# Mean layers of a graph network: weights applied ahead of the gather, and the last chunk of a layer placed behind the first gather of the next

**Trace summary.** The page is one execution under the profiler, slowest core; times in us unless marked ns, Lnnn a source line. Parts: engine busy times, 40 slices in busy tenths (PEclk is TensorE's granted clock), DMA queues, the critical chain, the costliest instruction groups (busy, mean ns, idle before and its releaser), DMA issues. The chain is left out here.

```text
span 1770.8 us, 24953 instructions
## 1 busy us (share of the span) xinstructions
PE 1477.6 (83%) x8597; PEld 1006.8 (57%) x8597; DVE 746.4 (42%) x1615; ACT 638.7 (36%) x1029; POOL 151.2 (9%) x194
## 2 busy tenths in 40 slices
PE   2858887999997518898527599999999999986999
PEld 2548886888886505566326444454445454573445
DVE  8588863444444336776268321121112021232111
ACT  0449993434333217655237411221122001042222
POOL 1100000000001340000252400000000000020000
PEclk9958887999998559999858799999999999967999
DMA  7013448333310243440230466456545655110001
GB/s 186 12 36 125 132 130 174 78 77 76 76 20 1 67 142 130 141 141 21 65 77 1 106 142 126 87 101 130 128 86 99 132 107 105 18 33 3 20 15 38
DMA packets 131017, 149.80 MB, mean 85 GB/s; under 512 B 22968, under 2 KB 122376, under 8 KB 130182
## 3 DMA queue, kind: packets, MB, share of 16 engines
q1 hardware_dynamic: 122214, 138.15, 33.6%
q0 software_dynamic: 8736, 10.77, 2.2%
HBM read 114.96 MB, written 34.22 MB: 84 GB/s over the span
## 5 line engine op out<-in xcount | busy, mean ns | idle before, releaser
L1658 PE MATMUL pa<-a_chunk,parts 125*128 125x500 f16 (+1 forms) x2100 | 411.4, 356 | 11.6 <-issue 6.5
L1658 PEld LDWEIGHTS pa<-a_chunk,parts 125*128 125x128 f16 x2100 | 193.1, 98 | 223.2 <-issue 22.5
L912 PE MATMUL acc<-h,e 125*125 125x257 f32 x1250 | 276.0, 384 | 15.2 <-DVE e L890 15.2
L912 PEld LDWEIGHTS acc<-h,e 125*125 125x125 f32 x1250 | 237.2, 190 | 53.9 <-DVE e L890 15.9
L847 ACT ACTIVATE et<-s_part,t_bias 125x500 f32<-125x500 f32 (+1 forms) x175 | 113.2, 664 | 180.5 <-DVE e L890 166.8
L1790 DVE TENSOR_TENSOR rows_all<-pa,dinv_all 128x500 f32<-128x500 f32 (+1 forms) x42 | 26.2, 623 | 339.2 <-PE pa L1658 339.2
L890 DVE SCALAR_TENSOR_TENSOR e<-et,a_chunk 125x500 f32<-125x500 f32 (+1 forms) x175 | 106.6, 622 | 146.9 <-PE acc L912 131.0
L1725 ACT ACTIVATE rows_all<-rows_all 128x500 f16<-128x500 f32 (+1 forms) x42 | 24.2, 575 | 397.7 <-DVE rows_all L1790 397.7
L667 ACT ACTIVATE ai<-count 125x500 f16<-125x500 f32 (+1 forms) x175 | 107.1, 761 | 30.3 <-PE count L708 29.8
L1245 PE MATMUL pye<-w2p,hmp 128*128 128x256 f16 (+1 forms) x768 | 92.2, 284 | 22.9 <-DVE hmp L1336 14.8
L1245 PEld LDWEIGHTS pye<-w2p,hmp 128*128 128x128 f16 (+1 forms) x768 | 79.7, 110 | 35.3 <-issue 22.3
(11 more groups left out here) (373 smaller groups left out, 1939.8 us busy)
## 6 DMA issues: line engine op xcount, KB each, us to landing
a_chunk<-AT_dram SPq DMA_DIRECT2D x23, 2734.4 KB
AT_dram<-at SPq DMA_DIRECT2D x25, 683.6 KB
w<-in_L_ffn_w SPq DMA_DIRECT2D x16, 1024.0 KB, 8.4
a_chunk<-AT_dram SPq DMA_DIRECT2D x23, 317.4 KB
buf_dram<-zeros SPq DMA_DIRECT2D x4, 1024.0 KB, 15.2
xe<-buf_dram SPq DMA_DIRECT2D x8, 512.0 KB, 8.9
ybuf_dram<-yo POOLq DMA_DIRECT2D x24, 128.0 KB, 5.3
X<-in_x SPq DMA_DIRECT2D x1, 2800.0 KB
```

What stands on the lines that cost most here:

```text
L912: mm = nc.tensor.matmul(acc[k][b][:], e[:, j % UN, b * B:(b + 1) * B], h1[:, j, :], start=(j == 0), stop=(j == NB - 1))
L1658: mm = t_.matmul(pa[ch.k][m][:, 0:ch.nb * B], parts[l % 2][:, q, j, m * P:(m + 1) * P], a_chunk[:, ch.k, j, 0:ch.nb * B], start=(q == 0 an ...
```

**Old kernel.**

| | us |
|---|---|
| Time before, median of 3 runs (lowest, highest) | 1766.88 (1764.49, 1772.28) |
| The profiled execution, its span | 1770.8 |
| PE busy, share of span | 1477.6, 83% |
| DVE busy, share of span | 746.4, 42% |
| ACT busy, share of span | 638.7, 36% |
| First stage of the mean network: first load to last h_t | 874.3 to 992.0 |
| Second stage: first load to last statistics | 994.4 to 1563.6 |
| First matmul of the gather of layers 1 and 2 | 1018.15, 1194.85 |

**Reference program.**

```python
def _L1_gnn_ref(x, W_in, b_in, W_agg, W_self, b_hid, W_out, b_out, edge_index):
    ...
    h = x @ W_in + b_in
    deg = jax.ops.segment_sum(jnp.ones_like(dst, dtype=h.dtype), dst, num_segments=n)
    deg = jnp.maximum(deg, 1.0)[:, None]
    for l in range(n_layers):          # 3 layers
        agg = jax.ops.segment_sum(h[src], dst, num_segments=n) / deg
        h = jax.nn.relu(agg @ W_agg[l] + h @ W_self[l] + b_hid[l])
    return h @ W_out + b_out
...
x = x + _L1_gnn_ref(_layernorm(x, axis=-1), ..., edge_index)
```

**Change tried.** In the first stage all seven weight matrices are loaded, bounded and split (before, six in the second stage, and `W_out` not at all), the broadcast of the inverse degrees `dinv` moves to the second stage behind the first chunk, and the rows that go into the gather are h times `W_agg[0]`, made from `h_t` in three float16 products. In the layers, what is gathered is already multiplied by `W_agg`: PE adds only the product with `W_self` (`own`), DVE puts the two together, and the rows for the next layer are h times the next `W_agg` (in the last layer times `W_out`) in three float16 products instead of transposes. The products of a layer's last chunk stand inside the first gather of the next layer. Cut to its core:

```diff
+                    for n, name in enumerate(("L1_gnn_W_agg", "L1_gnn_W_self")):
+                        for l in range(LAYERS):
+                            sp.dma_start(w_all[:, n * LAYERS + l], io[name][l].rearrange("(k p) f -> p k f", p=P)).then_inc(s_w32, 16)
+                    sp.dma_start(w_all[:, 2 * LAYERS], io["L1_gnn_W_out"].rearrange("(k p) f -> p k f", p=P)).then_inc(s_w32, 16)
                     sp.dma_start(b_out[:], bc(io["L1_gnn_b_out"], B, 0)).then_inc(s_ol, 16)
-                    sp.dma_start(dinv[:], bc(io["dinv_dram"], P, 0)).then_inc(s_dl, 16)
-                    sp.wait_ge(s_wl, 16)
                     sp.wait_ge(s_ol, 16)
-                    sp.wait_ge(s_dl, 16)
...
+                    for l in range(LAYERS + 1):
+                        dve.wait_ge(s_norm, 2 * (l // 2) + 2)
+                        v.tensor_reduce(w_bound[:, l:l + 1], norms[l], AX.X, ALU.max).then_inc(s_wb, 1)
+                    dve.wait_ge(s_wb, LAYERS + 1)
...
+                    n = 1
+                    for l in range(LAYERS):
+                        at = bound[:, l + 1:l + 2]
+                        v.tensor_scalar(at, w_bound[:, l:l + 1], bound[:, l:l + 1], b_sum[:, KD * (l + 1):KD * (l + 1) + 1],
+                                        ALU.mult, ALU.add).then_inc(s_sc, 1)
+                        dve.wait_ge(s_sc, n + 1)
...
+                    n = float16_scale(nc, dve, s_sc, n, h_scale[:], h_inv[:], bound[:])
+                    v.tensor_scalar(bias_s[:], bias[:, 0:KD], h_scale[:, 0:1], None, ALU.mult)
+                    v.tensor_tensor(inv[:], w_inv[:], h_inv[:], ALU.mult)
+                    v.tensor_tensor(to_h[:], w_scale[:, 0:LAYERS], h_scale[:, 0:LAYERS], ALU.mult).then_inc(s_sc, 1)
+                    dve.wait_ge(s_sc, n + 1)
+                    v.tensor_tensor(to_h[:], to_h[:], h_inv[:, 1:LAYERS + 1], ALU.mult)
...
-                    def biased(t, u, first):
-                        dve.wait_ge(s_pn, t + 1)
-                        if not first:
-                            dve.wait_ge(s_lo, t - UN + 1)
-                            dve.wait_ge(s_hi, t - UN + 1)
-                        v.tensor_tensor(hn[:, u, :], pn[u % 2][:], b_in[:], ALU.add).then_inc(s_hn, 1)
-
-                    def second_part(t, u, first):
+                    def rows_lo(t, u, first):
                         dve.wait_ge(s_hi, t + 1)
-                        v.scalar_tensor_tensor(parts[0][:, 1, t, :], hn[:, u, :], scale[0:B, 0, 0:1], parts[0][:, 0, t, :],
+                        v.scalar_tensor_tensor(parts0[:, 1, t, :], pn[u % 2][0:B, 0, :], to_rows[0:B, 0:1], parts0[:, 0, t, :],
...
-                    for t in range(NB + 2):
+                    weights_lo(0)
+                    for t in range(NB + 4):
                         g, u = divmod(t, UN)
-                        for lag, part in enumerate((out, biased, second_part)):
-                            if 0 <= t - lag < NB:
-                                part(t - lag, (t - lag) % UN, t - lag < UN)
+                        if t < NB:
+                            out(t, u, t < UN)
+                        if t >= 4:
...
+                    for i in range(1, 2 * LAYERS + 1):
+                        weights_lo(i)
...
+                    act.wait_ge(s_w32, 16 * (2 * LAYERS + 1))
+                    for i, (l, at) in enumerate(W_OF):
+                        if i >= 2:
+                            act.wait_ge(s_norm, W_OF[i - 2][0] + 1)
+                        nc.scalar.activation(w_abs[:, i % 2], w_all[:, at], ACT.Abs).then_inc(s_wabs, 1)
...
+                    act.wait_ge(s_sc, 14)
+                    weights_hi(0)
...
+                        if t >= 4:
+                            rows_hi(t - 4, (t - 4) % UN, t - 4 < UN)
...
+                    for i in range(1, 2 * LAYERS + 1):
+                        weights_hi(i)
...
+                    for i, (l, at) in enumerate(W_OF):
+                        pe.wait_ge(s_wabs, i + 1)
+                        first, last = i % 2 == 0, i % 2 == 1 or l == LAYERS
+                        for k in range(KD):
+                            mm = t_.matmul(norms[l], c["ones"][:], w_abs[:, i % 2, k, :], start=(first and k == 0), stop=(last and k == KD - 1))
+                        if last:
+                            mm.then_inc(s_norm, 1)
+                    pe.wait_ge(s_wb, LAYERS + 1)
...
-                            pe.wait_ge(s_hn, t - gap(u, 2) + 1)
                             pe.wait_ge(s_ft, 2 * (t - gap(u, 2)) + 1)
-                        for k in range(KD):
-                            mm = t_.matmul(pn[u % 2][:], norm.xt[:, u, k, :], w_in[:, k, :], start=(k == 0), stop=(k == KD - 1))
-                        mm.then_inc(s_pn, 1)
...
+                    def products(t, u, first):
+                        pe.wait_ge(s_ht, t + 1)
+                        if first and u == 0:
+                            pe.wait_ge(s_wlo, 1)
+                        if not first or u >= 2:
+                            pe.wait_ge(s_lo, t - gap(u, 2) + 1)
+                        for n, (a, b) in enumerate(PARTS):
+                            for k in range(KD):
+                                mm = t_.matmul(pn[u % 2][0:B, 0, :], h_t[:, a, k, bass.ds(t * B, B)], wp[:, 0, b, k, :],
+                                               start=(n == 0 and k == 0), stop=(n == 2 and k == KD - 1))
+                        mm.then_inc(s_pn, 1)
+                    staggered(pe, turn, body, skip, products)
...
-                        def step(ch, _):
+                        def step(ch, _, l=l):
                             if ch is None:
                                 return
                             sp.wait_ge(s_pa, C0 + 2 * (ch.g - 1))
-                            if ch.k == 1:
-                                sp.wait_ge(s_wlo, LAYERS)
-                            load(ch)
+                            split_dma(sp, a_chunk[:, ch.k, :, 0:ch.nb * B], at_v[:, :, ch.nodes()], s_chunk[ch.k])
+                            if l == 0 and isinstance(ch.c, int) and ch.c == 0:
+                                sp.dma_start(dinv[:], bc(io["dinv_dram"], P, 0)).then_inc(s_dl, 16)
                         layer(sp, l, step)
 
...
+                    def gather(l, ch, m, js, begin, end):
+                        for q in range(2):
+                            for j in js:
+                                mm = t_.matmul(pa[ch.k][m][:, 0:ch.nb * B], parts[l % 2][:, q, j, m * P:(m + 1) * P],
+                                               a_chunk[:, ch.k, j, 0:ch.nb * B], start=(begin and q == 0 and j == js[0]),
+                                               stop=(end and q == 1 and j == js[-1]))
+                        if end:
+                            mm.then_inc(s_pa, 1)
...
-                    def weights(l, ch):
+
+                    def own(l, ch):
+
                         w = ch.nb * B
-                        pe.wait_ge(s_alo, C0 + 2 * (ch.g + 1))
-                        pe.wait_ge(s_hs, C0 + 2 * ch.g)
-                        pe.wait_ge(s_wlo, l + 1)
+                        pe.wait_ge(s_z, C0 + 2 * ch.g)
                         if l:
                             pe.wait_ge(s_ht, C0 + ch.g - NC + 1)
                         for m in range(KD):
                             ms = slice(m * P, (m + 1) * P)
                             for n, (a, b) in enumerate(PARTS):
                                 for k in range(KD):
-                                    t_.matmul(pw[m][:, 0:w], wp[:, l, 0, a, k, ms], aggp[:, ch.k, b, k, 0:w], start=(n == 0 and k == 0), stop=False)
-                                for k in range(KD):
-                                    mm = t_.matmul(pw[m][:, 0:w], wp[:, l, 1, a, k, ms], h_t[:, b, k, ch.nodes()], start=False,
-                                                   stop=(n == 2 and k == KD - 1))
-                            mm.then_inc(s_pw, 1)
-
-                    def turn(l, ch):
-
-                        pe.wait_ge(s_hs, C0 + 2 * (ch.g + 1))
+                                    mm = t_.matmul(pw[m][:, 0:w], wp[:, LAYERS + l, a, k, ms], h_t[:, b, k, ch.nodes()],
+                                                   start=(n == 0 and k == 0), stop=(n == 2 and k == KD - 1))
+                        mm.then_inc(s_ps, 1)
+
+                    def products(l, ch):
+
+                        at = l + 1 if l < LAYERS - 1 else 2 * LAYERS
+                        pe.wait_ge(s_ht, C0 + ch.g + 1)
                         pe.wait_ge(s_lo, C0 + ch.before)
                         for b in range(ch.nb):
-                            bs = slice(b * B, (b + 1) * B)
-                            for m in range(KD):
-                                if l < LAYERS - 1:
-                                    mm = t_.transpose(pt[b // 2][:, b % 2, m * P:(m + 1) * P], hs[:, ch.k, m, bs], c["ident"][:])
-                                else:
```

(126 more changed lines are left out.)

110 lines of the change are left out of this document (22 added, 88 removed).

**Outcome.** The edit saved 0.50% of the run time.

| | us |
|---|---|
| Before, median of 6 runs (lowest, highest) | 1766.76 (1763.26, 1772.28) |
| Changed, median of 6 runs (lowest, highest) | 1758.65 (1752.90, 1760.19) |
| Ratio, 95% interval | 0.9950 (0.9933 to 0.9967), 8.1 us less |
| The same, repeated later beside 11 runs of before | 1755.02 against 1766.06; 0.9935 (0.9909 to 0.9961), 11.0 us less |

What follows compares the result with a forecast made beforehand. TensorE's columns were taken to set the time inside the mean layers, but only up to each layer's end, where the next load decides. The terms 0 - 10 - 6 - 9 + 8 = -17 gave 1750 us, between 1737 and 1763.

Steps and rivals of the forecast that it cites:

- Layers 1 and 2 gain nothing: Changes of layer: the load leaving when the last full chunk is gathered stays put; 28.8 us ahead become 28.3, nothing gained.
- Layer 3 loses 10 us on the way and 6 at its end: Layer 3: about 10 us off up to the last full chunk, about 6 behind it, 21.7 us becoming about 16.
- The second stage starts 9 us earlier: Second stage's start: weights gone, gather waits for its chunk alone, some 14 us in instead of 24; 9 us off.
- The first stage grows by 8 us: First stage: bounding seven matrices, two blocks of lag and splits add about 15 us, dropped bias additions save 7; net 8.
- The sum, 17 us: Whole kernel: 0 - 10 - 6 - 9 + 8 = -17 us, which gives 1750 us.

**Why the prediction was right in its mechanism, and where its terms were off.**

The change makes the kernel 8.1 us faster (0.9950, interval 0.9933 to 0.9967), and 11.0 us in a repeat. The main cause is the last of the three layers: from its first gather to the end of the stage the trace shows 176.5 us instead of 191.6. There the weight products of a chunk fell from 24 matmuls to 12 (5.07 to 2.53 us) and the float32 output product was replaced by a shorter float16 one (3.5 to 2.62 us), and no later load absorbs what that saves. This attribution is read from the rows; neither of the two was taken back by itself. The forecast was 1750 us with a range of 1737 to 1763, and the measured 1758.65 lies inside, but the gain is only about half of the 17 us forecast. The forecast said five things.

**Layers 1 and 2 gain nothing, since the next layer's first load, not TensorE, starts the next gather.** Right: the two layers took 354.99 us before and 354.80 after. The load still goes out when the last full chunk has been gathered, the gather follows 18 to 19 us later, and the work removed in between came back as waiting, 6.43 and 7.10 us instead of 2.64 and 3.86. With those two loads left out in both kernels, the same layers took 339.5 us after the change and 347.6 before it, so 8.1 us of gain are there and hidden. The timed distance between the two kernels was 16.9 us without the loads, against 8.1 and 11.0 with them in other measurements.

**Layer 3 loses 10 us on the way and 6 at its end.** Right, in both parts: 16 us were forecast and 15.1 are in the trace, 9.5 up to the second half of the last full chunk's gather and 5.6 behind its start. The 24 products of a chunk take 2.62 us, as forecast; the new chain through VectorE and ScalarE (combine, relu, split) showed as a wait of 2.25 us near the end of each layer and of 2.85 us once more at the end of layer 3.

**The second stage starts 9 us earlier, as its first chunk lands 14 us after the stage begins.** This term was mis-sized: the chunk landed after 18.85 us, and the start gained 4.9. I took a full rate of about 250 GB/s for the whole load. Held apart from everything behind it, the load still took 17.56 us for 3.1 MB, with 228 GB/s falling to 176 and 57 at its end; contention with the loads behind it is about 1.3 us of the 18.85. The trace of the kernel before already held a nearer size: at its two changes of layer the gather started 18.04 and 19.25 us after the same load went out, and the forecast used the first of these for the layers, but not for the start of the stage. The Trainium skill, page "DMA: Bandwidth & Descriptors", section on the anatomy of one DMA, gives about 2.0 us plus the bytes over 436 GB/s for a transfer issued by GpSimd, which would be an estimate of 9.2 us here. This case's trace disagrees for this load, of 1000-byte runs issued by SyncE; the measurement decides. The same page, section on why a DMA increments its semaphore by 16, says that the number of DMA engines used is the largest one up to 16 that divides the slowest dimension of both sides; for the load's second part of 13 partitions that would be 13. The falling rate at the end is in line with that, but the runs don't isolate it.

**The first stage grows by 8 us, 15 added and 7 saved.** The net was near, 6.0 in the trace, but by luck: its two sides were both too small, and the errors nearly cancelled. With the bounds of the seven weight matrices left out (no absolute values, no products with ones, no maxima, and ScalarE waiting for the seven loads only behind the first expert rows) the stage took 109.1 us instead of 126.1, and the kernel 1740.78 us instead of 1755.02 beside it. So the bounds, with the wait for the loads ahead of them, cost about 17 us in the trace and 14 in the timing, and the other edits of that stage save 11 against before. The forecast had the bounds, the lag and the splits together at 15 us. It did not weigh that ScalarE first waits for all seven loads (9.11 us in the trace) and that the expert rows stand behind it in ScalarE's order: they were weighed from 896.06 on, 27 us into the stage, against 7 us without the bounds. How much of the 11 us comes from the bias additions dropped on VectorE and how much from the broadcast of the inverse degrees moved away wasn't tried; in the kernel before, the first expert rows were weighed at 885.50, 11 us into the stage, and the fourth and fifth only from 894.74 on, waiting for their transfers.

**The sum, 17 us.** The same terms in the trace: +6.0, -4.9, -0.2 and -15.1, together -14.2. The timed medians give 8.1 and 11.0. A trace is one execution, and those scatter: the traced one of the changed kernel was the fastest of its six, and in the trace of the repeat the touched stretches are 12.5 us shorter than before instead of 14.2, beside a timed 11.0. The untouched part ahead took 867.5 to 876.0 us in eight profiles, and differed by 5.4 us between the first two. How much of the gap between 14.2 us in the touched stretches and 8.1 us between whole runs is such scatter was not measured; it stays open.

**The placement of a layer's last chunk behind the next gather** had no term in the forecast. Put back ahead of the gather, the kernel took 1754.43 us (0.9914, interval 0.9882 to 0.9945), and layers 1 and 2 took 352.2 us instead of 354.8 (355.5 in the repeat): in the trace the new placement costs about 1.3 us per change of layer instead of hiding anything. The 0.9 us of products fit into the wait for the load; placed behind it they cost their own time and a wait of 1.09 us for the last rows. In the timing the two kernels' intervals overlap.

**What to carry to other kernels.**

When you add up savings, look for every load that goes out on a fixed event: what is removed behind that event becomes waiting, until the load itself goes out earlier or gets shorter. Here the kernel got 14 to 18 us faster with the two loads at the changes of layer left out (it needs them, so that is a bound and not a version to use), and 14 us faster with the bounds at the head of the first stage left out, each more than the 8 to 11 us of the whole change. Take the length of a load from a row of the same load in the same kernel, with its start and its end, and not from its rate in the middle. Work that is moved into an earlier stage is paid at the place it takes in each engine's order; ahead of the stage's own first input it delayed everything, and 17 us were lost for a preparation that only the scales needed.

**What the runs showed of the hardware.**

- A load of 3.1 MB in runs of 1000 bytes, 112 and 13 partitions in two transfers, takes 17.6 us with nothing queued behind it. In its middle, from 2 to 12 us after its start, the trace shows 222 to 267 GB/s, in its last 4 us 176 and 57 GB/s.
- A wait of TensorE can cost more than itself. In the changed kernel the granted clock was 1.00 (2.4 GHz) in the stretch in which TensorE ran out of work and 0.50 (1.2 GHz) for the first 4 us or so of the gather after the wait of 6.43 us. Each row gives a stretch and its length, busy time and number of instructions of TensorE, its weight loads, VectorE, ScalarE and GpSimd, then the granted clock, the DMA share and GB/s:

```profile
1183.00:1186.00 3.00, 1.13 (x21) 0.96 (x18) 0.89 (x3) 0.96 (x3) 0.00 (x0) 1.00 1.00 151
1186.00:1189.00 3.00, 0.00 (x0) 0.00 (x0) 0.48 (x1) 0.42 (x1) 0.00 (x0) 0.88 1.11 144
1189.00:1192.00 3.00, 1.44 (x4) 0.58 (x5) 0.00 (x0) 0.00 (x0) 0.00 (x0) 0.50 1.13 224
1192.00:1195.00 3.00, 3.00 (x8) 1.06 (x7) 0.00 (x0) 0.00 (x0) 0.00 (x0) 0.50 1.12 270
1195.00:1198.00 3.00, 3.00 (x15) 1.37 (x14) 0.00 (x0) 0.00 (x0) 0.00 (x0) 0.98 1.12 205
```

  In the stretch from 1192 to 1195 us 8 matmuls were run, and 15 in the next of the same length. The stretches begin with the one in which the last chunk's gather ended. This is no cost of the longer wait alone: in the kernel before, where TensorE stood still for 0.51, 0.55 and 2.64 us in a row with little work between, the next gather started at the same clock:

```profile
1194.80:1197.80 3.00, 2.95 (x8) 1.11 (x9) 0.00 (x0) 0.00 (x0) 0.00 (x0) 0.50 1.12 226
```

- After one and the same short wait the clock fell in one place and not in another. Behind the wait of 2.25 us near the end of layer 1 of the changed kernel the granted clock was 0.68 and 0.76 in the next two stretches of 3 us, and 24 products took 4.1 us; at the same place of layer 2, after 2.24 us, it stayed at 1.00, and they took 2.67 us. So about 1.4 us of difference between two executions can come from there.
- Eight float32 transposes of 128 columns cost 0.87 us (1068.09 to 1068.96 in the kernel before, layer 1), 0.11 us each, about what a float16 product of 256 columns costs in the changed kernel (2.62 us for 24). So the transposes dropped in layers 1 and 2 bought only 0.87 us per chunk for 2.62 us of products.
